# A four-block vision tower: experts and mixers interleaved by a slot plan, expert up matmuls in plain fp32 over 64 rows

### What does this kernel compute?

```python
h = tok(x, W, b)                 # 2-level Haar, 7 maps resized to 8x8, feat @ W + b
h = h + gated_attn(ln(h))        # sum_i sigmoid(u_i + q_t + c_t) . w0, causal
h = h + moe0(ln(h))              # 8 experts, 128 wide, gelu; one top-2 routing for each image; norm inside
h = h + softmax_attn(ln(h))      # Wq, Wk, Wv
h = h + moe1(ln(h))              # 8 experts, 64 wide, gelu, top 2 of each token; adds its input
h = h + rwkv(ln(h))              # time mix, cumsum(k), Toeplitz W
h = h + moe2(ln(h))              # its own norm again; 8 experts, 256 wide, gelu, top 2
h = h + linear_attn(ln(h))       # 8 heads: (q_h s^T * tril) (E_h s)
h = h + moe3(ln(h))              # 16 experts, 128 wide, relu, top 2; norm at the end
# an expert, dense over all tokens, weighted by a combine matrix that is zero outside the top 2:
y = sum_e combine[:, e] * (act(x @ w1[e] + b1[e]) @ w2[e] + b2[e])
```

### Which lines change?

- The tokens of every stage after the gated attention go in 4 groups of 1024 (16 images). A group passes through all sublayers by itself: a plan made when the program is built gives every expert step (one chunk of one group, 176 in all) and every piece of a mixer, a routing or a norm its slot. In a slot each engine does its part of the expert step and the pieces due, TensorE the expert step first and ScalarE and VectorE the pieces first.
- The up product is one fp32 matmul for 512 tokens over 64 rows; two token halves lie on partitions 0 to 63 and 64 to 127. The split into high and low parts, `WH`, `WL` and their preparation go. The down product puts the two halves of one chunk side by side.
- The weights of block 0, the same for all tokens of an image, are multiplied in directly; of block 2 one spread serves two chunks. Weights stand on both row ranges.
- The two norms in a row of block 2 become one pass with a combined factor. Mixers use both row ranges.
- Images lie contiguous for a partition in DRAM; the token matmuls take 128 rows, 8 instead of 32. In the gated attention one activation covers both halves, and VectorE reads one operand from PSUM. All first expert weights are loaded at the start. The output is stored by group.

```diff
             for r in range(4):
-                for o in range(4):
-                    for h in range(2):
-                        ins = nc.tensor.matmul(PS[64 * h:64 * h + 64, r, :], ZS[:, :, 8 * o + 4 * h + r],
-                                               w["tokW"][:, o, :], start=o == 0, stop=o == 3)
+                for h in range(2):
+                    ins = nc.tensor.matmul(PS[64 * h:64 * h + 64, r, :], ZS[:, :, 4 * h + r], w["tokW"], start=True, stop=True)
                 ins.then_inc(s_feat, 1)
...
+            for k in range(16):
                 for q in range(4):
                     ni = 16 * (q + 1)
...
+                    s.wait_ge(s_preA, 4 * k + q + 1)
+                    if q >= 2:
+                        s.wait_ge(s_preB, 2 * k + q - 1)
+                    g = GATE[:, 2 * (k % 2):2 * (k % 2) + 2, 16 * q:16 * q + 16, 0:ni]
+                    nc.scalar.activation(g, g, ACT.Sigmoid).then_inc(s_gate, 1)
...
+        QCB = PS[:, 4:8, :].rearrange("p b (k i) -> p (b k) i", k=8)
...
+                    for hh in range(n):
+                        pair = k + 16 * hh
+                        u = U[:, pair:pair + 1, 0:ni].broadcast_to([P, 16, ni])
+                        c = QCB[:, pair, 16 * q:16 * q + 16].unsqueeze(2).broadcast_to([P, 16, ni])
...
-            def up(g, p, first, fresh_banks=False, before_last=lambda: None):
-                if not first and not fresh_banks:
-                    M.wait(pe, "hact", g * nch + 2 * p - 2)
-                for i in range(2):
-                    c = 2 * p + i
-                    z = PS[:, ZB + c % 4, :]
-                    x = XTR[:, bass.ds(g * 512, 512)]
-                    nc.tensor.matmul(z, WH[:, c * P:(c + 1) * P], x, start=True, stop=False)
-                    if not first:
-                        M.wait(pe, "scaled", g * nch + 2 * p - 1 + i)
-                    if i == 1:
-                        before_last()
-                    nc.tensor.matmul(z, WL[:, c * P:(c + 1) * P], x, start=False, stop=True).then_inc(M["mm1"], 1)
-                    nc.tensor.matmul(PS[:, BB + i, :], SEL[0:e3, c * P:(c + 1) * P], WT3[0:e3, bass.ds(g * 512, 512)],
-                                     start=True, stop=True).then_inc(M["wbc"], 1)
-            def down(g, p):
-                M.wait(pe, "scaled", g * nch + 2 * p + 2)
-                for i in range(2):
-                    c = 2 * p + i
-                    ins = nc.tensor.matmul(PS[64 * i:64 * i + 64, YB, :], W2[:, c, :], HW[:, c % 4, :],
-                                           start=False, stop=(p == NPR - 1), skip_group_check=True)
-                ins.then_inc(M["mm2"], 1)
...
+        NCH, NE = (8, 4, 16, 16), (8, 8, 8, 16)
+        GELU = (ACT.Gelu, ACT.Gelu, ACT.Gelu, ACT.Relu)
+        SHARE = (1, 1, 2, 1)
+        ZB, BB, YB = 0, 2, 4
+        BLOCKS = [(n, g) for n in range(4) for g in range(MG)]
+        FINISH = (14, 8, 8, 9)
+        MIXED_AT = (0, 15, 20, 27)
+        SPACING = (0, 4, 4, 8)
+        CLAIMS = {"setup": [(1, "b1", 1, 2), (2, "aw", 1, 3)],
+                  "finish": [(3, "back", 1, 4)],
+                  1: [(0, "x", 1, 1), (1, "g", 1, 2), (1, "v", 1, 2), (2, "s", 2, 3), (4, "p", 1, 5), (5, "o", 2, 6),
+                      (10, "tokens", 1, 11), (11, "logits", 2, 12), (14, "weights", 1, 15)],
+                  2: [(0, "x", 1, 1), (1, "k", 2, 3), (3, "v", 2, 4), (5, "c", 1, 6), (8, "w", 1, 9), (9, "r", 1, 10), (10, "o", 2, 11),
+                      (15, "tokens", 1, 16), (16, "logits", 2, 17), (19, "weights", 1, 20)],
+                  3: [(0, "x", 1, 1)]
+                  + [(at + o, f"{name}{b}{k}", 2, at + o + 1) for b, at in enumerate((1, 9))
+                     for o, name, k in ((0, "q", 0), (1, "q", 1), (2, "s", 0), (3, "z", 0), (4, "s", 1), (5, "z", 1))]
+                  + [(at + o, f"{name}{b}", 1, at + o + 1) for b, at in enumerate((1, 9)) for o, name in ((6, "r"), (7, "o"))]
+                  + [(22, "tokens", 1, 23), (23, "logits", 2, 24), (26, "weights", 1, 27)]}
+        LENGTH = {"setup": 5, "finish": 15, 1: 16, 2: 21, 3: 28}
+        RING = (5, 6, 7)
...
+        def plan():
+            at, banks, begin, steps = {}, {}, {}, []
+            free = {b: (0, 0) for b in RING}
+            held = {b: None for b in RING}
+            going, done_at, m, c, t, newest = [["setup", 0, 0, 0]], {}, 0, 0, 0, -99
+            def reached(kind, n, g, offset):
+                return offset in at.get((kind, n, g), {})
+            while going or m < len(BLOCKS):
+                if m < len(BLOCKS):
+                    n, g = BLOCKS[m]
+                    if c > 0 or n == 0 or reached(n, n, g, MIXED_AT[n]):
+                        if c == 0:
+                            begin[n, g] = t
+                        steps.append(t)
+                        c += 1
+                        if c == NCH[n]:
+                            going.append(["finish", n, g, 1 - 1])
+                            m, c = m + 1, 0
+                for n in (1, 2, 3):
+                    for g in range(MG):
+                        if (n, n, g) not in at and reached("finish", n - 1, g, FINISH[n - 1]) and t >= newest + SPACING[n]:
+                            if not any(x[0] == n and x[2] == g for x in going):
+                                going.append([n, n, g, 0])
+                                newest = t
+                for thread in sorted(going, key=lambda x: (x[0] != "finish", x[0] != "setup", x[2], x[1])):
+                    kind, n, g, o = thread
+                    for b in RING:
+                        if held[b] is not None and held[b][0] == (kind, n, g) and held[b][1] <= o:
+                            held[b] = None
+                    wanted = [x for x in CLAIMS[kind] if x[0] == o]
+                    taken = {}
+                    for _, name, count, until in wanted:
+                        runs = [RING[i:i + count] for i in range(len(RING) - count + 1)]
+                        runs = [r for r in runs if all(held[b] is None and b not in taken for b in r)]
+                        if not runs:
+                            break
+                        chosen = min(runs, key=lambda r: max(free[b] for b in r))
+                        for b in chosen:
+                            taken[b] = (name, until)
+                            free[b] = (t, len(banks) + len(taken))
+                        banks[name, n, g] = chosen
+                    else:
+                        for b, (name, until) in taken.items():
+                            held[b] = ((kind, n, g), until)
+                        at.setdefault((kind, n, g), {})[o] = t
+                        thread[3] += 1
+                        if thread[3] > LENGTH[kind]:
+                            going.remove(thread)
+                t += 1
+            return at, banks, steps, t + 3
+        AT, BANKS, SLOT, SLOTS = plan()
+        STEPS = [(n, g, c) for n, g in BLOCKS for c in range(NCH[n])]
+        STEP_IN = {t: k for k, t in enumerate(SLOT)}
+        SPREADS = [sum(1 for n, g, c in STEPS[:k + 1] if n > 0 and c % SHARE[n] == 0) for k in range(len(STEPS))]
...
+        def expert_up(pe, k):
+            n, g, c = STEPS[k]
+            if c == 0 and n == 0:
+                pe.wait_ge(s_xtc, g + 1)
+            if c == 0 and n > 0:
+                ring.wait_drained(pe, ("tokens", n, g))
+            if n == 2 and g == 0 and c == 0:
+                pe.wait_ge(s_scale1, 1)
+            if k >= 1:
+                pe.wait_ge(s_hact, k)
+            for b in range(2):
+                r = slice(64 * b, 64 * b + 64)
+                ins = nc.tensor.matmul(PS[:, ZB + b, :], w[f"w1_{n}"][r, c * P:(c + 1) * P], XM[r, g * 512:(g + 1) * 512],
+                                       start=True, stop=True)
+            ins.then_inc(s_up, 1)
+        def rows(n, b):
+            return slice(64 * b, 64 * b + 3 * NE[n])
+        def weights_spread(pe, k):
+            n, g, c = STEPS[k]
+            if n == 0 or c % SHARE[n]:
+                return
+            if c == 0:
+                ring.wait_drained(pe, ("weights", n, g))
+            pe.wait_ge(s_scaled, k)
+            e = c // SHARE[n]
+            for b in range(2):
+                ins = nc.tensor.matmul(PS[:, BB + b, :], w[f"sel_{n}"][rows(n, b), e * P:(e + 1) * P],
+                                       WT3[rows(n, b), g * 512:(g + 1) * 512], start=True, stop=True)
+            ins.then_inc(s_spread, 1)
+        def expert_down(pe, k):
+            n, g, c = STEPS[k]
+            if c == 0:
+                m = BLOCKS.index((n, g))
+                if m >= 1:
+                    pe.wait_ge(s_yevac, m)
+                if n > 0:
+                    pe.wait_ge(s_b2, n)
+                    ring.wait_drained(pe, ("weights", n, g))
+                    for part in range(3):
+                        for b in range(2):
+                            nc.tensor.matmul(PS[64 * b:64 * b + 64, YB, :], B2S[rows(n, b), n - 1, part, :],
```

(173 more changed lines are left out.)

1643 lines of the change are left out of this document (768 added, 875 removed).

### What did one profiled run look like?

How to read it: one execution, slowest core, us unless ns; L and a number is a source line. 1 busy time by engine, 2 the same in 40 slices (tenths; PEclk the granted TensorE clock), 3 DMA queues, 4 the chain that set the end, 5 groups by cost and what they waited for, 6 DMA issues and landing times.

```text
span 1340.1 us, 15958 instructions
## 1 busy us (share of the span) xinstructions
PE 1080.2 (81%) x5215; PEld 487.8 (36%) x5215; DVE 682.4 (51%) x1315; ACT 504.6 (38%) x874; POOL 298.1 (22%) x318
## 2 busy tenths in 40 slices
PE   2697555439997847999977799999898758999995
PEld 0235111223333546333756333333334352333331
DVE  0124988363677265445468455555404463555553
ACT  0003777332433223211614344444563223444442
POOL 7007697220234120011405000000200020111112
PEclk9766777866998566655775599999999956999998
DMA  9900000300000000000000000000000000000001
GB/s 249 260 1 1 0 0 0 64 7 1 0 0 0 32 1 1 0 0 0 32 0 0 1 1 0 0 0 0 0 0 1 2 0 0 0 0 0 0 0 31
DMA packets 19902, 23.16 MB, mean 17 GB/s; under 512 B 10220, under 2 KB 18000, under 8 KB 19568
## 3 DMA queue, kind: packets, MB, share of 16 engines
q1 hardware_dynamic: 14576, 17.83, 5.3%
q0 software_dynamic: 2032, 3.25, 1.0%
q10 hardware_dynamic: 3248, 1.47, 0.5%
HBM read 20.45 MB, written 2.10 MB: 17 GB/s over the span
## 4 chain that ended last, share of the span: by engine, by line
PE 68%; DVE 10%; ACT 7%; DMA 5%; POOL 5%; issue 4%; ACTq 0%; DVEq 0%; SPq 0%; POOLq 0%
PE PS L753 14%; PE PS L740 12%; PE PS L746 9%; PE PS L745 7%; DMA BIG<-in_x 4%; PE PS L781 3%; POOL LNS L145 3%; ACT BIG L348 2%; PE PS L1222 2%; PE PS L694 2%; PE PS L766 2%; PE PS L205 2%; DVE BIG L365 1%; PE PS L1245 1%; PE PS L1256 1%
## 5 line engine op out<-in xcount | busy, mean ns | idle before, releaser
L801 ACT ACTIVATE BIG<-PS,p_b 128x512 f32<-128x512 f32 x352 | 242.0, 688 | 385.7 <-PE PS L745 384.6
L855 DVE TENSOR_TENSOR BIG<-BIG,PS 128x512 f32<-128x512 f32 x352 | 241.6, 687 | 254.7 <-ACT BIG L801 253.7
L753 PE MATMUL PS<-BIG,p_w 128*64 128x512 f32 x704 | 209.3, 675 | 1.2 <-DVE BIG L855 1.2
L740 PE MATMUL PS<-XTR,WH 128*128 (+1 forms) x352 | 190.4, 541 | 7.3 <-DVE BIG L618 4.6
L745 PE MATMUL PS<-XTR,WL 128*128 (+1 forms) x352 | 151.9, 432 | 0.4 <-DVE BIG L860 0.4
L746 PE MATMUL PS<-BIG,p_sel 24*128 (+3 forms) x352 | 146.4, 416 | 0.0
L740 PEld LDWEIGHTS PS<-XTR,WH 128*128 128x128 f32 x352 | 71.1, 202 | 181.6 <-issue 108.5
L365 DVE TENSOR_TENSOR BIG<-XT 128x256 f32 (+5 forms) x96 | 97.7, 1090 | 26.5 <-ACT XT L333 16.6
L290 PE MATMUL PS<-BIG,W0S 128*32 128x512 f32 (+3 forms) x512 | 58.7, 574 | 51.8 <-ACT BIG L348 51.8
L945 POOL TENSOR_SCALAR LNS<-LNS 128x4 f32<-128x4 f32 x40 | 8.6, 216 | 395.9 <-DVE LNS L928 395.7
L365 POOL TENSOR_TENSOR BIG<-XT 128x768 f32 (+3 forms) x32 | 87.0, 2738 | 27.7 <-PE PS L290 22.2
(11 more groups left out here) (239 smaller groups left out, 1404.0 us busy)
## 6 DMA issues: line engine op xcount, KB each, us to landing
BIG<-in_x SPq DMA_DIRECT2D x8, 1568.0 KB, 25.2
W1S<-in_w SPq DMA_DIRECT2D x2, 1024.0 KB, 4.8
p_w<-in_w POOLq DMA_DIRECT2D x2, 512.0 KB, 9.7
h_scratch<-H SPq DMA_DIRECT2D x8, 128.0 KB, 2.3
out<-H SPq DMA_DIRECT2D x2, 512.0 KB, 5.7
W1S<-in_w POOLq DMA_DIRECT2D x1, 512.0 KB, 10.9
H<-h_scratch SPq DMA_DIRECT2D x2, 256.0 KB, 5.0
H<-h_scratch ACTq DMA_DIRECT2D x2, 256.0 KB, 6.5
```

The lines of the kernel that those rows point to most:

```text
L740: nc.tensor.matmul(z, WH[:, c * P:(c + 1) * P], x, start=True, stop=False)
L753: ins = nc.tensor.matmul(PS[64 * i:64 * i + 64, YB, :], W2[:, c, :], HW[:, c % 4, :], start=False, stop=(p == NPR - 1), skip_group_check=True)
L801: nc.scalar.activation(HB[:, c % 4, :], PS[:, ZB + c % 4, :], M.act, bias=w[f"b1_{n}"][:, c:c + 1]).then_inc(M["hact"], 1)
L855: nc.vector.tensor_tensor(HW[:, c % 4, :], HB[:, c % 4, :], PS[:, BB + c % 2, :], ALU.mult).then_inc(M["scaled"], 1)
```

### How long did it take before?

| what | value |
|---|---|
| time, median of 3 | 1372.73 us (1366.0 to 1386.71) |
| profiled execution: its time, and the span of its profile | 1342.18 us, 1340.1 us |
| busy: TensorE, its weight loads, VectorE, ScalarE, GpSimd | 1080.2, 487.8, 682.4, 504.6, 298.1 us |
| mean granted clock of TensorE | 0.803 of full speed |
| ScalarE activation of a chunk, VectorE multiply of a chunk | 688 ns, 687 ns |

### What was predicted before the run?

TensorE was taken to bound the expert steps, with mixers moved into their slots. About 270 us for the front and 645 for the blocks made 915, or 925 with the gap between profiled and timed runs; range 850 to 1020.

### Faster or slower?

Run time went down by 28.4%.

The changed kernel takes 958.75 us (median of 10, 957.15 to 960.13), the kernel before 1380.15 us in the same session (median of 10, 1335.41 to 1396.82): ratio 0.7156, 95% interval 0.7133 to 0.7178. The profiled execution took 959.66 us and its span is 957.8 us, against 1340.1 before. The forecast was 925 us within 850 to 1020.

What follows compares the result with a forecast made beforehand.

Steps and rivals of the forecast that it cites:

- The step: Expert step of 1024 tokens: TensorE takes 2.2 us plus its weight spread, about 432 us over 176 steps.
- the activation hides under TensorE's work: Expert step: ScalarE and VectorE need at most 1.4 us each for 1024 columns and hide under TensorE.
- Mixers: Mixers moved into the expert slots: their 233 us of TensorE at low clock become about 140 at a higher one.
- Waits and empty slots: Behind the front: 35 us for slots without an expert step and the tail, 40 for waits of in-order engines.
- The front: Before the first expert product: 128-row token matmuls cut most of a 28 us stretch; 302 us becomes about 270.
- some more: Front, gated attention: merged gate activations give a further gain, with no size of its own.
- the sum of 915: Whole kernel: front and blocks together 915 us, 925 with the gap between profiled and timed runs.
- The rival way: Up halves run serially, some 1.8 us; mixer pieces stall all engines, 6 us over 215 slots: near 1560 us; slower 0.01.

### Why was the prediction right, and which of its terms were off?

**The cause.** The medians fell from 1380 to 959 us. The profiles account for 382 us of that, the difference of their spans (1340.1 and 957.8); the other 39 are not attributed, since the profiled execution of the kernel before was one of its fastest. Everything up to the first expert product went from 302 to 245 us, a gain of 57. Behind it lie the other 325. The table splits that time by what TensorE does, each of its records counted up to the start of the next; "staged" is the changed kernel with the same steps and pieces in separate stages.

| TensorE behind the front, us | before | changed | staged |
|---|---|---|---|
| expert products | 576 | 425 | 429 |
| mixers, routing, turning back | 338 | 191 | 297 |
| idle | 124 | 97 | 262 |
| together | 1038 | 713 | 988 |

The largest cause is that the mixer work runs in the slots of the expert steps. With the same instructions in separate stages the kernel took 1227 us, 268 more: TensorE idled for 262 us instead of 97, and its mixer work took 297 us instead of 191, at a clock of about 0.55 in the mixer stages where the interleaved stretches have 0.74 to 0.96. Against the kernel before, this share is smaller, since the staged kernel's mixer stages are slower than the old ones (497 us with the tail against 399). About 178 of the 382 us is an estimate from rows of the two kernels, with the mixers' own cheaper matmuls inside it; no run shows those alone.

The second cause is the cheaper expert step. At the same staging the expert stages went from 638.3 to 491.7 us, 147 less. A bare step of 1024 tokens went from 2.96 to 2.34 us, 109 us over 176 steps, and in block 1, where the kernel before had a granted clock of 0.55, the higher clock adds to it. Within TensorE's time the spreads lost most, from 119 to 36 us; the ups went from 260 to 201. Putting both up matmuls of a pair on the same 64 rows costs 153 us, but that is the price of serial fp32, slower than the float32r passes of the kernel before. Putting the spreads of blocks 1 to 3 back to one row range and one for every chunk costs 20 us.

By an estimate that weights each TensorE record with the clock granted at its start, 114 of the 325 us are cheaper expert products, 90 are less other work, 95 the higher clock and 27 less idle time.

**The step, forecast at 2.2 us plus its spread, 432 us in all: right in size, wrong in what sets it.** I took the two 64-row halves to overlap as two down products do, 1.1 us a pair. They do: 1.13 us, and 1.98 when both are put on the same rows. But I added whole records, which overlap: 1.13 + 1.08 + 0.39 us are 2.60, and the step takes 2.34. The 1.94 us that I put down for the old up products are 1.33 from start to start for the same reason. I also wrote that the activation hides under TensorE's work. It does not. The up pair has only two PSUM banks and waits for the activation of the step before (1.18 us until that starts, 1.11 while it runs). In block 0, without spreads, the bare step is still 2.34 us with 2.07 us of matmuls. The multiply (1.22 us) does hide. That 432 stands beside a measured 425 is partly luck: records added whole, against a clock that was not full throughout.

**Mixers, 140 us of TensorE: too low by 51.** I started from 233 us of TensorE in the mixer stages, read from stretches with rough borders. The expert products of block 2 end at 961 us and not at 1020, so much of the linear attention was booked as expert time; all that is not an expert product came to 338 us. It became 191. This is the term that was off most.

**Waits and empty slots, 75 us: low by 22.** TensorE was idle for 97 of the 713 us. 40 of these lie in one stretch of 153 us around block 1, whose four steps a group are too few to cover the mixers on either side; the granted clock there was 0.74, against 0.95 later.

**The front, 32 us: too low by 25.** The token matmuls went from about 24 us (64 instructions from 75.4 to 99.5) to under 4 (16 instructions from 76.2), as forecast. The gated attention was the miss. I put down only "some more" for merged activations; the stretch of its gate activations went from 107 us to 74. What did most of it was reading one operand from PSUM: with the operand back in SBUF the kernel took 990.5 us, 32 more, and VectorE's adds took 1098 ns instead of 731, GpSimd's 2762 instead of 1691. The merged activations are not shown apart. With the operand in PSUM ScalarE never waited and its activations filled the stretch, 74.4 us; unmerged they took 84.1 before, so merging may give up to 10 us once the adds are fast. The Trainium skill states the mechanism, in "SBUF — State Buffer", section "SBUF: two separate sides": VectorE and GpSimd share one port pair, which a VectorE instruction with two SBUF inputs and a GpSimd instruction that reads SBUF hold against each other. By that rule a VectorE operand in PSUM frees the pair, and this run agrees: both engines' adds took half as long again or more when it went back.

**So the total.** I had 270 us for the front and 645 for all behind it. The front came out 25 us shorter and the rest 68 longer; the profile ended 43 us above the sum of 915. That the halves overlap and that mixers fit into the slots was right; the front and the mixers erred in size in opposite directions, and part of the closeness is that.

**The rival way** (halves not overlapping, every piece stalling all engines at 6 us a slot) did not happen: from one expert step of blocks 2 and 3 to the next it took 3.2 us in the median, and under 4.7 in nine of ten. Yet a step of 6 us exists: with separate stages and the up pair on the same rows the steps of block 2 took 6.06 us on average, by serial ups at half clock and not by stalls.

### What carries over to other kernels?

A product over 64 rows leaves half of the array free: lay two independent halves of the data on the two row ranges and issue their matmuls back to back, and the pair costs little more than one (1.06 us from start to start, where two in a row take 1.91). Price a sequence of matmuls by their starts: durations that overlap add up to too much, here by a fifth (697 us for 576). Look for the loop between two engines as well as for the busiest one: with one pair of banks between matmul and activation, the step is the sum of both. When VectorE and GpSimd work side by side on operands in SBUF, let VectorE read one of them from PSUM if it is there anyway. Interleaving stages keeps TensorE at work, but a stage with few steps can't cover its neighbours, and it is there that engine and clock are lost. Price a plan by its empty slots, and by the clock the trace shows there.

### What did the runs show of the hardware that I had not expected?

**A fully busy TensorE can stay at half clock.** In the kernel with separate stages and both up matmuls on the same rows, TensorE was busy for all of 315 us at a granted clock of 0.50 (1.2 GHz; the ends of matmuls are modelled in the trace, so short gaps may hide), and later in the same execution a step went from 5.85 us to 3.18 at 2.4 GHz. It entered the stage from a mixer stage at 0.55. But the kernel with separate stages alone came from a mixer stage at 0.55, and rose to 0.96. The same matmuls in the interleaved order were granted 0.99 from 570 us on. The kernel before does it too: in its experts 1 TensorE was busy for 99.4 of 99.8 us at a mean of 0.55, while the same instructions ran at 1.00 in block 2. The Trainium skill, "TensorE: Matmul & The Clock Gate", section "What's actually happening", says that the clock follows how busy the engine has been; that does not foretell this run, and the measurement decides. What separates the cases stays open: no run here varied it alone.

**The tighter kernel is also the steadier one.** Ten executions of the kernel before lie between 1335 and 1397 us; the later ones at 1370 to 1394 had a mean granted clock of 0.764 to 0.784, the profiled one at 1342 had 0.803. Ten of the changed kernel lie within 3 us, at 0.866 to 0.875.

**Serial fp32 costs more than the float32r split, paired fp32 less.** From start to start at full clock, two fp32 products of 512 columns over 64 rows took 1.91 us one after the other and 1.06 on two row ranges; the four float32r passes over 128 rows that they replace took 1.33. The durations of the records hide this: they are 1.98 us for serial fp32 and add up to 1.79 for float32r, because float32r records overlap their neighbours (one is 0.50 us long, and the next starts 0.34 us after it).
